# Strips of the adjacency matrix turned in place in one ring of nine 2 MB slots, and the last factor taken before the variance

**Profile.** How to read it: one execution, slowest core, us unless ns; L and a number is a source line. 1 busy time by engine, 2 the same in 40 slices (tenths; PEclk the granted TensorE clock), 3 DMA queues, 4 the chain that set the end, 5 groups by cost and what they waited for, 6 DMA issues and landing times. The chain is left out here.

```text
span 701.1 us, 14929 instructions
## 1 busy us (share of the span) xinstructions
PE 607.0 (87%) x6750; PEld 327.0 (47%) x6750; DVE 512.7 (73%) x330; ACT 108.3 (15%) x371; POOL 47.6 (7%) x67
## 2 busy tenths in 40 slices
PE   0899999999999999999998999866868778687784
PEld 0755666666666666666665763321313223132232
DVE  7999666666666696666666879867878678786784
ACT  3122222222222222222222210000000000000000
POOL 0610000000000000000000022101101011010111
PEclk9999999999999999999999969989899899898998
DMA  8999999999999999999777877999999999999980
GB/s 239 349 350 349 344 344 338 321 313 305 310 297 312 295 296 295 294 297 294 240 241 241 204 158 246 364 352 363 352 374 363 362 372 355 369 357 356 364 267 13
DMA packets 178179, 214.81 MB, mean 306 GB/s; under 512 B 12028, under 2 KB 136644, under 8 KB 178116
## 3 DMA queue, kind: packets, MB, share of 16 engines
q1 hardware_dynamic: 141312, 158.66, 70.9%
q10 hardware_dynamic: 35460, 53.98, 23.5%
q0 software_dynamic: 1344, 1.22, 0.5%
HBM read 211.21 MB, written 1.31 MB: 303 GB/s over the span
## 5 line engine op out<-in xcount | busy, mean ns | idle before, releaser
L785 DVE STREAM_TRANSPOSE big<-big 128x2048 f32<-128x2048 f32 x100 | 221.7, 2278 | 103.7 <-PE H L453 103.6
L841 DVE STREAM_TRANSPOSE big<-big 128x4096 f32<-128x4096 f32 x49 | 215.4, 4426 | 63.5 <-DMA big<-in_adj_dram 52.3
L573 PE MATMUL H<-big,e_sb 128*64 128x512 f32 x800 | 201.2, 651 | 61.9 <-DVE big L841 61.4
L446 PE MATMUL H<-big,t_sb 32*64 32x512 f32 x2560 | 178.4, 595 | 2.3 <-ACT t_sb L631 2.3
L423 PE MATMUL TT<-big,e_sb 128*64 128x256 f32 x1600 | 176.2, 379 | 0.0
L573 PEld LDWEIGHTS H<-big,e_sb 128*64 128x64 f32 x800 | 59.3, 149 | 188.6 <-issue 147.6
L423 PEld LDWEIGHTS TT<-big,e_sb 128*64 128x64 f32 x1600 | 113.2, 137 | 55.0
L631 ACT COPY t_sb<-TR 32x126 f32<-32x126 f32 x320 | 81.8, 256 | 277.5 <-PE TR L435 273.2
L453 PE MATMUL H<-big,t_sb 32*64 32x256 f32 x1280 | 101.9, 376 | 0.0
L446 PEld LDWEIGHTS H<-big,t_sb 32*64 32x64 f32 x2560 | 91.1, 133 | 20.8 <-issue 9.3
L453 PEld LDWEIGHTS H<-big,t_sb 32*64 32x64 f32 x1280 | 49.7, 132 | 54.2 <-PE H L453 28.3
(11 more groups left out here) (128 smaller groups left out, 192.5 us busy)
## 6 DMA issues: line engine op xcount, KB each, us to landing
big<-in_adj_dram SPq DMA_DIRECT2D x132, 1024.0 KB, 10.2
big<-in_adj_dram ACTq DMA_DIRECT2D x32, 1024.0 KB, 15.0
big<-in_adj_dram SPq DMA_DIRECT2D x32, 512.0 KB, 15.9
big<-in_adj_dram ACTq DMA_DIRECT2D x32, 512.0 KB, 17.2
big<-in_adj_dram SPq DMA_DIRECT2D x8, 256.0 KB, 15.6
big<-in_adj_dram ACTq DMA_DIRECT2D x8, 256.0 KB, 16.0
big<-in_x_dram SPq DMA_DIRECT2D x5, 256.0 KB, 5.2
res<-cen ACTq DMA_DIRECT2D x16, 64.0 KB, 5.7
```

What stands on the lines that cost most here:

```text
L446: return pe.matmul(H[r][HALF * a:HALF * a + HALF, :], t_sb[p, i % 2, b, :], main[p, b, a, :, :], start=(i == 0 and b == 0), stop=(i == PAN ...
L573: mm = pe.matmul(H[R % 2][a:a + HALF, :], f_sb[:, column_tile(v, part, c), :], unit_t(R * HALVES + h)[:, c, :], start=(h == 0 and c < 2), ...
L785: dve.transpose(dst.rearrange("p b q k -> p q b k"), natural(s).rearrange("p q (b c) -> p q b c", c=BLK)).then_inc(flipped, 1)
L841: dve.transpose(unit_t(h).rearrange("p c (b k) -> p b c k", k=BLK), strip_in(n)[:, :, part * HC * BLK:(part + 1) * HC * BLK] .rearrange("p ...
```

**Old kernel.**

| Quantity of the profiled execution | Value |
| --- | --- |
| its own time | 702.91 us |
| its span | 701.1 us |
| PE (TensorE matmul) busy | 607.0 us, 87% |
| DVE (VectorE) busy | 512.7 us, 73% |
| ACT (ScalarE) busy | 108.3 us, 15% |
| POOL (GpSimd) busy | 47.6 us, 7% |
| mean granted TensorE clock | 0.952 |
| moved by DMA | 214.81 MB, mean 306 GB/s |

**Task.**

```python
h = relu(layernorm(x))                       # x: 5120 x 64, adj: 5120 x 5120, all float32
u = par_u[0] * par_u[1] * (diag_u[:, None] * h[:2048] @ W_u) + h[:2048]
i = par_i[0] * par_i[1] * (diag_i[:, None] * h[2048:] @ W_i) + h[2048:]
e = concatenate([u, i])
h2 = adj @ (adj.T @ e)
x = x + layernorm(h2) * ln_gamma + ln_beta + h
f = relu(layernorm(x))
neigh = (adj @ f) / (adj.sum(axis=1, keepdims=True) + 1)
out = x + concatenate([f, neigh], axis=-1) @ W.T
```

**Modification.**

- Panels of the first pass lie in one ring of 20 chunks (four panels) and are flipped where they lie, once `share` has read them. The flip buffers are gone; a panel is loaded when the panel four before it has been through `add_panel`. The matmuls of `add_panel` read 32-column blocks out of 256-column rows, where they read contiguous rows.
- The second pass has 50 pieces of 2 MB in nine slots of the same memory, turned where they lie. The first nine (18.9 MB) are loaded as panels 17 to 20 of the first pass are done with; a later one when TensorE has multiplied the piece that its slot held. Four pieces are turned ahead of the middle stage. For four pieces of five a matmul covers 256 rows in place of 512.
- The last panel's slice of adj.T @ e is turned ahead of the `add_panel` of the panel before it.
- In the start stage ScalarE takes relu of the centred x, which is transposed and multiplied by W before the variance is there; the inverse deviation is multiplied in afterwards (into `scale` on VectorE, into h on GpSimd). Seven small loads move from ScalarE's queue to GpSimd's.

```diff
-    RING = 10
+    RING = 20
...
+    UNITS = GROUPS * HALVES
+    SLOT = 2 * CHUNK
+    SLOTS = 9
...
         def flipped_main(i):
-            at = FLIP0 + i % 2 * FLIP
-            return big[:, at:at + CB * MAIN * BLK].rearrange("p (b a t k) -> p b a t k", b=CB, a=2, t=HT)
+            at = i * CHUNKS % RING * CHUNK
+            return big[:, at:at + 4 * CHUNK].rearrange("p (a t c) -> p a t c", a=2, t=HT)
...
+        def piece(n):
+            at = n % SLOTS * SLOT
+            return big[:, at:at + SLOT].rearrange("p (b c) -> p b c", b=8 if n % HALVES < 4 else 16)
...
         def strips(g, n):
+            R, j = n // HALVES, n % HALVES
+            place = piece(n)[BLK * g:BLK * g + BLK, :, :]
+            c, w = (j // 2 * SPLIT // 2 + g * 512, 512) if j < 4 else (SPLIT + g * 256, 256)
             if R < 8:
+                rows_of = adj[0:SPLIT].rearrange("(a m r k) c -> a r k m c", a=2, m=16, r=G)[R // 4, R % 4]
+                m = slice(j % 2 * 8, j % 2 * 8 + 8) if j < 4 else slice(0, 16)
+                return [(place, rows_of[:, m, c:c + w])]
...
+        def panels_before(n):
+            return PANELS - 3 + (2 * n + 1) // CHUNKS
+        SP_ALONE = (7, 8)
+        FIRST = 4
...
         @block.sync
...
-                if s >= RING:
-                    sp.wait_ge(shared, s - RING + 1)
-                    sp.wait_ge(flipped, s - RING + 1)
+                if s >= RING and R == 0:
+                    sp.wait_ge(panel_used, 4 * (i - 3))
+                    sp.wait_ge(rest_odd, 2 * CB * (i - 3))
                 sp.dma_start(natural(s), a_chunk[R][:, :, i * CW:(i + 1) * CW]).then_inc(full[s % RING], 16)
             for n in range(UNITS):
+                if n < SLOTS:
+                    sp.wait_ge(panel_used, 4 * panels_before(n))
+                    sp.wait_ge(rest_odd, 2 * CB * panels_before(n))
                 else:
-                    sp.wait_ge(unit_t_full, turned_by(n - 3))
-                for g in range(2):
+                    sp.wait_ge(unit_used, n - SLOTS + 1)
+                for g in range(4 if n in SP_ALONE else 2):
...
         @block.gpsimd
...
+                             (bet[:, :], beta.partition_broadcast(P))]:
+                pool.dma_start(dst, src).then_inc(late_full, 16)
+            pool.wait_ge(rs0_ready, 1)
+            pool.wait_ge(h0T_psum, CHUNKS)
+            for k in range(CHUNKS):
+                pool.tensor_tensor(h0[:, tiles(k), :], h0[:, tiles(k), :], both(rs[:, tiles(k)], CT), ALU.mult)\
+                    .then_inc(h0_scaled, 1)
...
         @block.tensor
...
+            for k in range(CHUNKS):
+                turn_h0(k)
+                if k:
+                    times_w(k - 1)
+            times_w(CHUNKS - 1)
...
-                    return pe.matmul(H[r][HALF * a:HALF * a + HALF, :], t_sb[p, i % 2, b, :], main[p, b, a, :, :],
+                    return pe.matmul(H[r][HALF * a:HALF * a + HALF, :], t_sb[p, i % 2, b, :], main[p, a, :, b * BLK:(b + 1) * BLK],
...
+                if i == PANELS - 1:
+                    turn_t(i)
                 if i:
                     add_panel(i - 1)
-                turn_t(i)
+                if i < PANELS - 1:
+                    turn_t(i)
             add_panel(PANELS - 1)
...
+                    blocks = 16 if j < 4 else 8
+                    rows_in = slice(j % 2 * 256, j % 2 * 256 + 256) if j < 4 else slice(0, GW)
...
+                        mm = pe.matmul(H[R % 2][a:a + HALF, rows_in], f_sb[:, column_tile(v, c), :],
+                                       piece(n)[:, :, c * BLK:(c + 1) * BLK], start=(j == 0 and c < 2),
+                                       stop=(j == HALVES - 1 and c >= blocks - 2), skip_group_check=True)
                     mm.then_inc(unit_used, 1)
...
         @block.scalar
...
             for k in range(CHUNKS):
                 act.wait_ge(cen_ready, k + 1)
-                if k >= 2:
-                    act.wait_ge(sq_used, k - 1)
-                act.activation(by_tile(sq0[:, k % 2 * CT * E:(k % 2 + 1) * CT * E]), cen[:, tiles(k), :], ACT.Square)\
-                    .then_inc(sq_ready, 1)
+                act.activation(h0[:, tiles(k), :], cen[:, tiles(k), :], ACT.Relu).then_inc(h0_ready, 1)
+                act.activation(sq[:, tiles(k), :], cen[:, tiles(k), :], ACT.Square).then_inc(sq_ready, 1)
+                if k:
+                    copy_h0T(k - 1)
...
         @block.vector
...
-            for k in range(CHUNKS):
-                dve.scalar_tensor_tensor(h0[:, tiles(k), :], cen[:, tiles(k), :], 0.0, both(rs[:, tiles(k)], CT),
-                                         ALU.max, ALU.mult).then_inc(h0_ready, 1)
...
+                link(dve.tensor_reduce(s1[:, tiles(k)], xs[:, tiles(k), :], AX, ALU.add))
+                dve.scalar_tensor_tensor(cen[:, tiles(k), :], both(s1[:, tiles(k)], CT), -1.0 / E, xs[:, tiles(k), :],
+                                         ALU.mult, ALU.add).then_inc(cen_ready, 1)
...
+            inverse(rs, rs0_ready)
+            link(dve.tensor_tensor(scale[:, :], scale[:, :], rs[:, :], ALU.mult))
...
             def flip(i, R):
                 s = i * CHUNKS + R
-                dve.wait_ge(full[s % RING], 16 * (s // RING + 1))
...
+                dve.wait_ge(shared, s + 1)
+                blocks = natural(s).rearrange("p q (b c) -> p q b c", c=BLK)
+                dve.transpose(blocks, blocks).then_inc(flipped, 1)
...
+            def turn_piece(n):
+                dve.wait_ge(unit_full[n % SLOTS], loaded(n))
+                parts = 2 if n == UNITS - 1 else 1
+                w = (512 if n % HALVES < 4 else 256) // parts
+                for c in range(parts):
+                    blocks = piece(n)[:, :, c * w:(c + 1) * w].rearrange("p b (c k) -> p b c k", k=BLK)
+                    dve.transpose(blocks, blocks).then_inc(unit_t_full, 1)
...
                 for R in range(CHUNKS):
                     flip(i, R)
-                    if i == 0 and R == 1:
-                        panel_sum(0)
+                    if i == 0 and R == 1 or i == PANELS - 1 and R == 2:
+                        panel_sum(i)
...
+                if i == PANELS - 2:
+                    turn_piece(0)
...
+            for n in range(1, FIRST):
+                turn_piece(n)
...
+            for n in range(FIRST, UNITS):
+                turn_piece(n)
+                if n == FIRST:
+                    row_means()
+                if n >= HALVES and n % HALVES == 2:
+                    group_out(n // HALVES - 1)
             group_out(GROUPS - 1)
```

More of the change, by code:

```diff
@@ L101, in natural @@
             return big[:, n * CHUNK:(n + 1) * CHUNK].rearrange("p (q c) -> p q c", q=CT)
-        FLIP0 = RING * CHUNK
         def flipped_main(i):
-            at = FLIP0 + i % 2 * FLIP
-            return big[:, at:at + CB * MAIN * BLK].rearrange("p (b a t k) -> p b a t k", b=CB, a=2, t=HT)
+            at = i * CHUNKS % RING * CHUNK
+            return big[:, at:at + 4 * CHUNK].rearrange("p (a t c) -> p a t c", a=2, t=HT)
         def flipped_rest(i):
[L110 to L127, removed]
+            at = (i * CHUNKS % RING + 4) * CHUNK
+            return big[:, at:at + CHUNK].rearrange("p (t c) -> p t c", t=REST)
+        def piece(n):
+            at = n % SLOTS * SLOT
+            return big[:, at:at + SLOT].rearrange("p (b c) -> p b c", b=8 if n % HALVES < 4 else 16)
+        TEMP = SLOTS * SLOT
         hT = big[:, TEMP:TEMP + 6 * 512].rearrange("p (b n) -> p b n", b=6)
         NT0 = TEMP + 6 * 512
-        assert NT0 + 2 * GW <= FLIP0 + 2 * FLIP
+        assert NT0 + 2 * GW <= RING * CHUNK
         nT = big[:, NT0:NT0 + 2 * GW].rearrange("p (u r) -> p u r", u=2)
-        used = FLIP0 + FLIP
+        used = 3 * CHUNKS * CHUNK
         def start_place(n):
@@ L172, in gnn_kernel @@
         res_full = sem("res_full")
-        unit_full = [sem(f"unit_full{s}") for s in range(3)]
+        unit_full = [sem(f"unit_full{s}") for s in range(SLOTS)]
         ident_step = sem("ident_step")
@@ L191, in gnn_kernel @@
         h0_ready = sem("h0_ready")
+        rs0_ready = sem("rs0_ready")
+        rs1_ready = sem("rs1_ready")
+        rs2_ready = sem("rs2_ready")
+        h0_scaled = sem("h0_scaled")
         h0T_psum = sem("h0T_psum")
@@ L254, in group, with column_tile @@
             return slice(t, t + 4)
-        def column_tile(v, part, c):
-            s, r = divmod(part * HC + c, G)
+        def column_tile(v, c):
+            s, r = divmod(c, G)
             return 8 * r + 4 * v + s if v < 2 else MAIN + 2 * r + s
         def strips(g, n):
-            R, v = n // SPLITS, n % SPLITS
-            c, w = (v * SPLIT // 2 + g * SW, SW) if v < 2 else (SPLIT + g * SW // 2, SW // 2)
-            place = strip_in(n)[BLK * g:BLK * g + BLK, :, :]
+            R, j = n // HALVES, n % HALVES
+            place = piece(n)[BLK * g:BLK * g + BLK, :, :]
+            c, w = (j // 2 * SPLIT // 2 + g * 512, 512) if j < 4 else (SPLIT + g * 256, 256)
             if R < 8:
```

(140 more changed lines are left out.)

74 lines of the change are left out of this document (10 added, 64 removed).

**Estimate beforehand.** TensorE was taken to bound the first pass and transfers the second; an earlier start and last slice (3 + 2 us) and 18.9 MB preloaded end transfers 28 us sooner, about 28.5 us off 697.48: 669 us, within 659 to 684.

**Outcome.** Run time went down by 2.7%.

The changed kernel takes 683.78 us (median of 4, 679.88 to 685.86) beside 698.81 us for the kernel before (median of 4): ratio 0.973, 95% interval 0.968 to 0.978 (the two medians alone give 0.979). In a second set of runs the same pair gave 681.37 and 703.78 us, ratio 0.969 (0.966 to 0.972). So the change gains 2 to 3%: the medians differ by 15 us in the first set and by 22 in the second. The forecast was 669 us, with 659 to 684 as its range: the direction and the mechanism came out, but the time lies at the very end of the range, and two of the four runs lie above it.

A forecast was written before the change was run, and what follows sets the result against it.

The forecast's parts named there:

- TensorE bounds the first pass, so only its ends count: First pass: TensorE busy 150 of 150 us, from 28.84 to 392.87 us, so only shifting its two ends counts.
- strongest way to a slower time: First pass: matmuls reading 32-column blocks run half as long again, 4.7 us on 20 panels, 763 us; slower 0.06.
- The start gives 3 us: Start stage: transposes and W run under the variance, so e no longer waits in a row; 3 us.
- The last panel's slice, turned sooner, gives 2 us: End of first pass: 2 us more; with the start's 3 us the middle stage ends about 5 us sooner.
- The first slot comes free near 415.5 us: Start of second pass: with the middle stage about 5 us sooner, first slot free near 415.5 us, from 420.25.
- 86.0 MB are left then, 236 us at 365 GB/s, so the transfers end near 653 us: Second pass: 18.9 MB already loaded; with 2 us for the first landing, transfers end 28 us before 681.
- VectorE, with 46 turns to do, stays just ahead of the transfers: Second pass: 46 turns of 4.45 us, 205 us, and nine group outputs keep VectorE just ahead.
- The tail stays at 20 us, or loses one or two: After the last transfer: 20 us stay, or lose a microsecond or two, since the last loads are smaller pieces.
- 28.5 us off 697.48: Whole kernel: the sum of the gains, about 28.5 us off 697.48, giving 669 us; faster 0.91.

The follow-up runs named there:

- six variants: Six follow-up kernels, each with one edit to the changed kernel's start, piece queues, slot count, late loading or slot refill; measured 682.19 to 745.25 us.

**Why the prediction was nearly right, and what it mis-sized.**

The main cause of the gain: the second pass is bound by its transfers, and the change gives them more room, so 18.9 MB in place of 14.7 lie on the chip when TensorE begins to use them, and the transfers no longer rest for 10 us (6 GB/s from 416 to 426 us). With those 4.2 MB held back, in the same order on both queues, the ratio to the kernel before went from 0.969 to 0.986, 12 us. With a rest of 11 us put back it went to 0.989, 14 us. With the start put back alone the kernel took 4.0 us longer.

These three prices are not parts of one sum: holding bytes back and putting a rest in both leave the transfers idle, and the earlier start moves the rest. In the two profiled executions, which differ by 23 us, the second pass's transfers begin again some 10 us sooner (near 417 us in place of 426.5) and then run about 245 us where they ran 253, so they end 18 us sooner. The other 5 us are a shorter tail behind them; that part is read from the traces, and no run takes it alone. The timed runs bear out 15 to 22 us.

- *TensorE bounds the first pass, so only its ends count.* Right. TensorE is busy 150 of 150 us from 200 to 350 us in both kernels. The prediction's strongest way to a slower time, 763 us, was that matmuls that read 32-column blocks out of 256-column rows run half as long again. They cost nothing more (busy us, mean ns of one, before and then after):

```profile
L446 PE MATMUL H<-big,t_sb 32*64 32x512 f32 x2560 | 178.4, 595 | 2.3 <-ACT t_sb L631 2.3
```

```profile
L456 PE MATMUL H<-big,t_sb 32*64 32x512 f32 x2560 | 177.8, 590 | 0.0
```

  A panel in mid-pass takes 17.8 us in both, and from the second panel's start to the end of the pass it is 353.8 us before (39.09 to 392.87) and 353.9 us after (35.60 to 389.51).
- *The start gives 3 us.* Right in size: 3.5 us in the trace, 4.0 us when it was put back alone. The prediction did not see that e comes 4.6 us sooner and that the idle TensorE then begins at half its clock, which takes part of that back.
- *The last panel's slice, turned sooner, gives 2 us.* Wrong: nothing arrives, as the two figures of 353.8 and 353.9 us show. The wait it aimed at (2.3 us) is gone, and two of the same size together are there that the profile puts down to nothing it shows. TensorE's waits between 340 and 395 us (us in total, times, longest), first after, then before:

```profile
PE H L463 <- issue: 2.1, 2, 1.3
PE TR L530 <- ACT big L663: 0.8, 1, 0.8
PE TR L445 <- DVE tT L799: 0.7, 1, 0.7
```

```profile
PE H L446 <- ACT t_sb L631: 2.3, 1, 2.3
PE TR L517 <- ACT big L652: 1.0, 1, 1.0
```

  All six variants have these two waits too, 1.8 to 2.1 us together. What TensorE waits for in them wasn't tried and stays open.
- *The first slot comes free near 415.5 us.* The number is right, 415.6 us, but in part by luck. Of the 4.65 us, 3.4 come from the earlier end of the first pass. The middle stage takes 20.9 us in both kernels. The other 1.3 us, which nobody forecast, stand in for the 2 us of the last panel: the first 2 MB are multiplied in 5.2 us in place of 6.5, at a mean granted clock of 0.71 in place of 0.56.
- *86.0 MB are left then, 236 us at 365 GB/s, so the transfers end near 653 us.* The bytes were right, the rate was the mis-sized term: the last transfer releases VectorE at 662.3 us. The single stretch of 365 GB/s in the kernel before was taken for the whole pass. In that kernel the profile's rate is 359 GB/s over the pass, and it counts the stores of the output (1.3 MB) too. After, it is 353 GB/s from 420 to 450, 360 from 500 to 600, less at both ends, and 86 MB from 418 to 662 us are 352 GB/s over all.
- *VectorE, with 46 turns to do, stays just ahead of the transfers.* Right: in the second run of the changed kernel it stood still for 27.8 us waiting for transfers from 420 us on.
- *The tail stays at 20 us, or loses one or two.* Too high: 16 us after the last transfer, since with pieces of 2.1 MB only one turn is left then, where the kernel before had turns of a 4.2 MB strip still to do when its transfers stopped near 680 us.
- *28.5 us off 697.48.* These two terms cancel in part: the transfers end 9 us later than forecast, the tail is 4 us shorter, so the profiled executions differ by 23 us in place of 28.5. Another 5.4 us of the distance from 669 to 683.78 us are the base: all rows came from an execution of 702.91 us, but the sum was taken off the median of 697.48. Off 702.91 it gives 674.4, beside 679.88 us in the profiled execution after. The last 3.9 us are scatter: that execution was the fastest of its four, whose median is 683.78.
- *The slow stretch in the middle stage*, which the prediction left out, costs nothing. The last two pieces loaded ahead move at 212 GB/s, with the DMA engines full. Loading them on both queues changed nothing (682.19 beside 681.37 us), because no slot is free before 415 us anyway.

**What to carry to other kernels.**

Where a stage bound by transfers follows one that is not, count two things: how many bytes lie on the chip when the stage begins, and for how long the transfers then rest until the first memory is free again. Each entered the time at full price here, 12 us for 4.2 MB and 14 us for a rest of 11, while a faster or slower stretch of the same transfers ahead of that point is worth nothing if the memory is full anyway. Take the rate from the whole stage and the base from the execution that the rows come from. And where an engine's input comes sooner but the engine has stood idle, look at the clock that it is granted: 1.7 us of the start's gain went there.

**What the runs showed of the hardware that was not expected.**

Each strip transfer here fills 32 partitions; SyncE's two fill partitions 0 to 63, ScalarE's two 64 to 127. With both queues under way the transfers move 361 GB/s (390 to 396 us, 500 to 600 us), with SyncE's alone 212 GB/s (400 to 416 us, the pieces that it issues by itself, one half after the other), both at a full DMA share. With two pieces issued late by SyncE alone the second pass ran at 257 to 328 GB/s until 600 us and the kernel took 723.58 us; with the same two pieces late but issued by halves on both queues it ran at 350 to 360 GB/s and took 693.56 us. So 30 us hung on which queue issues two pieces out of 50, and a full DMA share does not say that the rate is full.

The traces show that it is the partitions filled and not the number of queues. From 35 to 50 us SyncE's queue is alone under way as well, with transfers that fill all 128 partitions, and moves 349 GB/s. And in the run of 723.58 us both queues are under way from 428 us on, with 0.42 and 0.39 MB in the first 4 us; but by its bytes since 416 us (1.64 MB at 428 us, 2.16 at 433) SyncE is then in the second two transfers of its first late piece, which fill partitions 64 to 127 as ScalarE's do. A moment later it is back at 0 to 63. The first two lines are SyncE's and ScalarE's queue from 428 to 432 us (packets, MB, share of the DMA engines' time); in the other two the last columns are DMA share and GB/s:

```profile
q1 hardware_dynamic: 212, 0.42, 54.4%
q10 hardware_dynamic: 217, 0.39, 51.2%
```

```profile
428.00:433.00 5.00, 5.00 (x40) 2.67 (x38) 0.00 (x0) 0.96 (x2) 0.00 (x0) 1.00 1.07 209
434.00:439.00 5.00, 4.81 (x44) 3.48 (x42) 4.66 (x2) 0.00 (x0) 0.00 (x0) 1.00 1.06 359
```

The Trainium skill's page "SBUF — State Buffer", section "Door 1: The DMA port swizzle", says that partitions 0 to 63 reach 8 of 16 ports, no more than 0 to 31 do, about 218 GB/s at most; the trace agrees, at 212. The same page's section "Can I just issue two DMAs to hit both halves?" says that two transfers to the two halves serialize, with 6% gained; here two queues on the two halves moved 361 GB/s in place of 212, and the measurement decides.
